# The first layer's first and last rounds written out without the work of missing tiles; weight quantisation moved into the first round

**Profile.** The page is one execution under the profiler, slowest core; times in us unless marked ns, Lnnn a source line. Parts: engine busy times, 40 slices in busy tenths (PEclk is TensorE's granted clock), DMA queues, the critical chain, the costliest instruction groups (busy, mean ns, idle before and its releaser), DMA issues. The chain is left out here.

```text
span 2706.0 us, 60149 instructions
## 1 busy us (share of the span) xinstructions
PE 2466.1 (91%) x21320; PEld 1953.2 (72%) x21320; DVE 1829.6 (68%) x6175; ACT 1322.3 (49%) x2673; POOL 513.2 (19%) x696
## 2 busy tenths in 40 slices
PE   4999999999999999999998378899788988698998
PEld 3888888888878888888887255555456676587776
DVE  5676767676777677676765567877776537454677
ACT  3444544454445444454453256666565653354543
POOL 2000000000000000000000021101156515776451
PEclk9999999999999999999999689999899999899999
DMA  3000000000000000000000100000015673577421
GB/s 97 2 26 26 26 1 26 26 26 20 7 27 27 25 3 26 26 26 1 26 9 5 36 1 9 9 9 9 1 33 149 180 198 94 149 220 214 117 54 29
DMA packets 168143, 135.36 MB, mean 50 GB/s; under 512 B 18784, under 2 KB 157152, under 8 KB 166368
## 3 DMA queue, kind: packets, MB, share of 16 engines
q1 hardware_dynamic: 151600, 105.40, 13.6%
q0 software_dynamic: 12288, 25.19, 3.1%
q10 hardware_dynamic: 4016, 1.38, 0.2%
HBM read 91.80 MB, written 58.98 MB: 56 GB/s over the span
## 5 line engine op out<-in xcount | busy, mean ns | idle before, releaser
L723 PE MATMUL bank<-V,PT 128*128 128x65 f32 x2048 | 255.9, 278 | 0.0
L350 ACT ACTIVATE AOT<-bank 128x512 f32<-128x512 f32 x128 | 77.2, 603 | 359.7 <-PE bank L740 359.7
L1451 DVE TENSOR_REDUCE b_MX<-bank 128x1 f32<-128x512 f32 (+3 forms) x304 | 193.9, 656 | 79.6 <-PE bank L1592 40.8
L723 PEld LDWEIGHTS bank<-V,PT 128*128 128x128 f32 x2048 | 238.2, 191 | 8.8
L332 ACT ACTIVATE tmp<-bank 128x512 f32<-128x512 f32 x264 | 166.9, 655 | 139.9 <-PE bank L681 139.8
L1195 ACT ACTIVATE b_PTb<-bank,b_scal 128x512 f32<-128x512 f32 x288 | 185.8, 689 | 89.1 <-PE bank L1620 47.7
L1110 POOL DMA_INDIRECT b_G<-sorted_out,b_POS x192 | 182.3, 949 | 209.5 <-DMA sorted_out<-b_OB 132.4
L274 POOL TENSOR_TENSOR hlo<-hT,hhi 128x512 fp32r<-128x512 f32 x17 | 27.2, 1599 | 980.7 <-ACTq L323 980.7
L1100 POOL DMA_INDIRECT sorted_in<-b_Y,b_POS x192 | 184.9, 963 | 57.7 <-issue 57.1
L551 DVE TENSOR_TENSOR PT<-bank,mask 128x512 f32<-128x512 f32 x256 | 164.2, 683 | 12.4 <-PE bank L706 12.4
L1226 ACT ACTIVATE b_Pb<-bank,b_nb 128x512 f32<-128x512 f32 x128 | 86.8, 682 | 174.5 <-DVE b_nb L1513 174.5
(11 more groups left out here) (258 smaller groups left out, 6008.5 us busy)
## 6 DMA issues: line engine op xcount, KB each, us to landing
b_WB<-c_leaves SPq DMA_DIRECT2D x288, 97.0 KB
sorted_in<-c_zero SPq DMA_DIRECT2D x96, 192.0 KB, 3.4
b_XB<-sorted_in SPq DMA_DIRECT2D x72, 256.0 KB, 3.3
sorted_out<-b_OB SPq DMA_DIRECT2D x72, 256.0 KB
xl<-L_attn_x SPq DMA_DIRECT2D x17, 256.0 KB, 2.9
x_mid<-xo SPq DMA_DIRECT2D x17, 256.0 KB, 2.0
b_X<-x_mid SPq DMA_DIRECT2D x8, 512.0 KB, 4.2
out<-b_O SPq DMA_DIRECT2D x16, 256.0 KB, 2.7
```

The lines of the kernel that those rows point to most:

```text
L723: ins = pe.matmul(ps[h][:, j * W:(j + 1) * W], PT[:, (2 * p + h) % 4, j, :], V[:, s % 2, 8 * half + 2 * j + h, :], start=False, stop=True, ...
L1451: freed(st, dve.tensor_reduce(mine[:, part, h:h + heads], ps, AX.X, ALU.max))
```

**Timings so far.**

| what | value |
|---|---|
| time of 3 runs | 2714.24 us median (2711.71 to 2717.81) |
| the profiled execution | 2707.75 us, span 2706.0 us, granted clock 0.971 |
| TensorE matmul busy | 2466.1 us, 91% of the span |
| VectorE / ScalarE / GpSimd busy | 1829.6 / 1322.3 / 513.2 us |
| first projection of the first round's tile on TensorE | at 39.43 us |
| small loads of the norms, issued by ScalarE's queue | 14, from 5.59 to 14.54 us |
| five weight loads behind them on the same queue | from 14.57 to 17.49 us |
| exp eviction of a q or k block on ScalarE (the group of 264) | 655 ns each |

**Task.**

```python
def _phi(x):
    return jax.nn.elu(x) + 1.0
# attention of the first layer, per batch, H = 16 heads of 64
Q, K, V = _phi(h @ Wq), _phi(h @ Wk), h @ Wv              # h = layernorm(x, ln1_g, ln1_b)
S, z = jnp.cumsum(KV, axis=2), jnp.cumsum(K, axis=2)      # KV = outer products of K and V per token
out = (jnp.einsum('bhti,bhtij->bhtj', Q, S) / jnp.maximum(jnp.einsum('bhti,bhti->bht', Q, z), 1e-6)) @ Wo
x = x + out
x = x + gelu(layernorm(x, ln2_g, ln2_b) @ Wf1) @ Wf2
# second MLP of the first layer
def ternary_quant(w):
    scale = 1.0 / jnp.clip(jnp.mean(jnp.abs(w)), 1e-05)
    wq = jnp.clip(jnp.round(w * scale), -1.0, 1.0) / scale
    return w + jax.lax.stop_gradient(wq - w)
h = gelu(layer_norm(x, ...) @ ternary_quant(w1).T + b1)
out = layer_norm(h, ...) @ ternary_quant(w2).T + b2
```

**Patch.** Every engine's program of the first layer is put in another order. The first round ("opening") has no tail steps, the last one ("closing") has no query steps, and the loops between run 14 rounds. VectorE's two nested loops become one loop per group of eight rounds. The first token tile, the identity and Wq are loaded first. The split of the projection weights is done in three parts, one for each of Wq, Wk and Wv, between other steps. Sums of absolute values, quantisation and transposes of W1 and W2 become steps of the opening round, and the quantisation's VectorE instructions are woven between others. Five larger weight loads are issued by ScalarE behind the first tile's queries. Buffers are no longer zeroed for the missing tile, and the raw projection weights lie in AOT instead of QT. Bookkeeping of counts is left out here.

```diff
+    QUANTISE = {("sc", 0): [("wsum", 0), ("wsum", 1)], ("sc", 5): [("wT", 0)], ("sc", 7): [("wT", 1)]}
+    opens = [x for st in steps if st[0] not in TAIL for x in QUANTISE.get(st, []) + [st]]
+    closes = [st for st in steps if st[0] not in ("q", "x1T")]
+    ends = [st for st in steps if st[0] in TAIL]
+    paired = {("tr", 2 * NS - 1): ("tr", 2 * NS - 2), ("v", 1, 1): ("v", 1, 0)}
+    first = Groups([("x1T",)] + ahead, [0] * NBANK)
+    opening = Groups(banks_of(opens), first.after(1), same=paired)
+    body = Groups(banks_of(steps), opening.after(1), same=paired, origin=1)
+    closing = Groups(banks_of(closes), body.after(ROUNDS - 2), same=paired)
+    final = Groups(ends, closing.after(1))
...
+        wraw, wquant = [hb[:, n, :] for n in range(2)], [hb[:, 2 + n, :] for n in range(2)]
         wabs = rs[:, 1, 3, 0:4]
-        wqkv_raw = QT[:, :, :].rearrange("p m n -> p (m n)")[:, 0:3 * H * DH].rearrange("p (w n) -> p w n", w=3)
...
+        wqkv_raw = AOT[:, :, :].rearrange("p m n -> p (m n)")[:, 0:3 * H * DH].rearrange("p (w n) -> p w n", w=3)
...
             load_tile(0, 0, 0)
+            sp.dma_start(ident[:, :], t["c_ident"]).then_inc(ident_loaded, 16)
+            for n, name in enumerate(("L0_attn_Wq", "L0_attn_Wk", "L0_attn_Wv")):
+                sp.dma_start(wqkv_raw[:, n, :], t[name]).then_inc(wqkv_loaded[n], 16)
+            for dst, src in ((mask[:, :], t["c_mask"]), (wraw[0].rearrange("p (m d) -> p m d", m=NF), t["L0_ffn_w1"].rearrange("(m p) d -> p m d", p=P)),
+                             (wraw[1], t["L0_ffn_w2"])):
+                sp.dma_start(dst, src).then_inc(w_loaded, 16)
+            clear(0)
+            load_tile(0, 1, 1)
+            clear(1)
             for g in range(NG):
-                with sp.Fori(g == 0, NC) as c:
+                with sp.Fori(2 * (g == 0), NC) as c:
                     load_tile(g, c, g * NC + c)
...
-            pool.memset(AOT[:, :, :], 0.0).then_inc(zeroed, 1)
-            pool.memset(xr[:, :, :], 0.0).then_inc(zeroed, 1)
...
-            pool.wait_ge(zeroed, 4)
-            pool.wait_ge(whi_ready, 1)
-            pool.tensor_tensor(wlo[:, :, :], wqkv_raw, whi[:, :, :].bitcast(F32), ALU.subtract).then_inc(split_w, 1)
+
+            def low_weights(n):
+
+                pool.wait_ge(whi_ready, n + 1)
+                pool.tensor_tensor(wlo[:, n, :], wqkv_raw[:, n, :], whi[:, n, :].bitcast(F32), ALU.subtract).then_inc(split_w, 1)
...
+            low_weights(0)
             low_part(0)
-            with pool.Fori(0, ROUNDS) as i:
+            low_weights(1)
+            low_weights(2)
+            low_part(1)
+            with pool.Fori(1, ROUNDS - 1) as i:
                 sums_of_residuals(body, i)
                 low_part(i + 1)
+            sums_of_residuals(closing, 0)
...
+            def split_weights(n):
+
+                act.wait_ge(wqkv_loaded[n], 16)
+                act.activation(whi[:, n, :], wqkv_raw[:, n, :], ACT.Copy).then_inc(whi_ready, 1)
+
+            norms = ("L0_attn_ln1_g", "L0_attn_ln1_b", "L0_attn_ln2_g", "L0_attn_ln2_b", "L0_ffn_ln1_g", "L0_ffn_ln1_b")
+            for n, name in enumerate(norms):
+                act.dma_start(lng[:, n:n + 1], t[name].rearrange("(p a) -> p a", a=1)).then_inc(ln1_loaded if n < 2 else w2_loaded, 16)
...
-            act.wait_ge(wqkv_loaded, 48)
-            act.activation(whi[:, :, :], wqkv_raw, ACT.Copy).then_inc(whi_ready, 1)
-            act.wait_ge(zeroed, 4)
+            split_weights(0)
...
+                    elif kind == "wsum":
+                        n = st[1]
+                        act.wait_ge(w_loaded, 48)
+                        act.activation(wquant[n], wraw[n], ACT.Abs, accum_out=wabs[:, n:n + 1]).then_inc(wabs_ready, 1)
...
+            act.wait_ge(xn_ready, 1)
+            act.wait_ge(ln1_loaded, 32)
+            act.activation(xs[:, :, :], xl[:, :, :], ACT.Copy).then_inc(x_used, 1)
+            run([("x1T",)], first, 0, None)
+            split_weights(1)
+            run(ahead[:4], first, 0, None)
+            split_weights(2)
+            run(ahead[4:], first, 0, None)
+            act.dma_start(wo[:, :, :], t["L0_attn_Wo"].rearrange("(m p) d -> p m d", p=P)).then_inc(w2_loaded, 16)
+            act.dma_start(wf1[:, :], t["L0_attn_Wf1"]).then_inc(w2_loaded, 16)
+            act.dma_start(wf2[:, :, :], t["L0_attn_Wf2"].rearrange("(m p) d -> p m d", p=P)).then_inc(w2_loaded, 16)
+            act.dma_start(b1r[:, :], t["L0_ffn_b1"].rearrange("(a n) -> a n", a=1).broadcast_to([P, HF])).then_inc(w2_loaded, 16)
+            act.dma_start(b2r[:, :], t["L0_ffn_b2"].rearrange("(a n) -> a n", a=1).broadcast_to([P, D])).then_inc(w2_loaded, 16)
+            run(opens, opening, 0, 0)
             act.wait_ge(w2_loaded, 16 * W2_DMAS)
-            act.wait_ge(xn_ready, 1)
-            act.activation(xs[:, :, :], xl[:, :, :], ACT.Copy).then_inc(x_used, 1)
-            run([("x1T",)] + ahead, first, 0, None)
-            with act.Fori(0, ROUNDS) as i:
+            with act.Fori(1, ROUNDS - 1) as i:
                 run(steps, body, i, i)
-            run([st for st in steps if st[0] in TAIL], final, 0, None)
+            run(closes, closing, 0, ROUNDS - 1)
+            run(ends, final, 0, None)
...
+
+                def quantise():
+                    for j in range(2):
+                        full(("wsum", j))
+                        sc, inv, q = rs[:, 1, 2, 2 * j:2 * j + 1], rs[:, 1, 2, 2 * j + 1:2 * j + 2], wquant[j]
+                        freed(("wsum", j), dve.tensor_scalar(sc, bank[grp.slot[("wsum", j)][0]][:, 0:1], 1.0 / (HF * D), 1e-5, ALU.mult, ALU.max))
+                        written(("wsum", j))
+                        yield
+                        for ins in (lambda: dve.reciprocal(sc, sc), lambda: dve.reciprocal(inv, sc),
+                                    lambda: dve.tensor_scalar(q, wraw[j], sc, 2.0, ALU.mult, ALU.min),
+                                    lambda: dve.tensor_scalar(q, q, -2.0, ROUND, ALU.max, ALU.add),
+                                    lambda: dve.tensor_scalar(q, q, ROUND, 1.0, ALU.subtract, ALU.min),
+                                    lambda: dve.tensor_scalar(q, q, -1.0, inv, ALU.max, ALU.mult),
+                                    lambda: dve.tensor_tensor(q, q, wraw[j], ALU.subtract)):
+                            n = step(ins())
+                            yield
+                            settle(n)
+                        dve.tensor_tensor(q, wraw[j], q, ALU.add).then_inc(wq_ready, 1)
+                        yield
...
                     elif kind == "x1T":
                         finish(1)
+                    elif st == ("wsum", 0):
+                        weaving[0] = quantise()
+                    elif kind == "wT":
+                        finish()
+                        dst = w1T[:, :] if st[1] == 0 else w2T[:, :, :].rearrange("p m d -> p (m d)")
+                        freed(st, dve.tensor_copy(dst, full(st)[:, :]))
...
-                        if p == 0:
+                        if p == 0 and grp is not closing:
                             weaving[1] = next_tile()
...
+            for g in range(NG):
+                if g:
+                    forget(g)
+                with dve.Fori(1 if g == 0 else g * NC, (g + 1) * NC - (g == NG - 1)) as i:
+                    base[0], count[0] = (i - 1) * DVE_ROUND + opening_steps, 0
+                    run(steps, body, i, i, i - 1)
                     assert count[0] == DVE_ROUND, count[0]
-            base[0], count[0] = ROUNDS * DVE_ROUND + setup_steps, 0
-            run([st for st in steps if st[0] in TAIL], final, 0, None, ROUNDS)
+            base[0], count[0] = (ROUNDS - 2) * DVE_ROUND + opening_steps, 0
+            run(closes, closing, 0, ROUNDS - 1, ROUNDS - 2)
+            run(ends, final, 0, None, ROUNDS - 1)
...
+                        if grp in (first, opening) and st[1] == 0 and kind == ("q" if grp is first else "k"):
+                            pe.wait_ge(split_w, 1 + (kind == "k"))
                         ps = take(st)
...
+                        if grp is opening and s + h == 0:
+                            pe.wait_ge(split_w, 3)
...
+                    elif kind == "wsum":
+                        j = st[1]
+                        pe.wait_ge(zeroed, 2)
+                        pe.wait_ge(wabs_ready, j + 1)
+                        ps = take(st)
+                        fill(st, pe.matmul(ps[:, 0:1], ones[:, :], wabs[:, j:j + 1], start=True, stop=True))
+                    elif kind == "wT":
+                        j = st[1]
+                        pe.wait_ge(wq_ready, j + 1)
+                        ps = take(st)
+                        for m in range(NF):
+                            ins = pe.transpose(ps[:, m * P:(m + 1) * P], wquant[j][:, m * P:(m + 1) * P], ident[:, :])
+                        fill(st, ins)
...
             run([("x1T",)] + ahead, first, 0, None, None, 0)
-            for i in range(ROUNDS):
```

(107 more changed lines are left out.)

**Predicted.** TensorE was taken to set the pace in the first layer's rounds (busy 1400.86 of 1405 us), with nothing pipelined before them. Savings of 24 + 15 + 5 = 44 us take 2714 to 2670 us, range 2659 to 2682.

**Effect.** New time over old: 0.9846, so faster.

| what | before | changed |
|---|---|---|
| median of the first runs | 2714.24 us (2711.71 to 2717.81) | 2675.19 us (2667.34 to 2678.2) |
| ratio, with its 95% interval | 1 | 0.9846 [0.9816, 0.9876] |
| on another chip, side by side | 2711.01 us (2704.37 to 2714.78) | 2670.65 us (2669.88 to 2674.1), ratio 0.9859 [0.9842, 0.9877] |
| span of the profiled execution | 2706.0 us | 2673.4 us; 2668.1 us on the other chip |

The account below looks back on a forecast made before the run.

Parts of the forecast that it names:

- 24 us from the start: Before the rounds: TensorE's first projection moves from 39.43 us to near 15 us, minus 24 us.
- 15 us from the first round: First round: matmuls of the missing tile, together 25 us, go and 10 us is given back, minus 15 us.
- 5 us from the last one: Last round: eight query blocks and a set of transposes go, about 6 us less an exposed eviction, minus 5 us.
- The pieces that it named: Start: fourteen small ScalarE loads, about 9 us; first split part about 0.9 us on ScalarE, 2.2 us on GpSimd.
- near 15 us: Start: the expected time of TensorE's first projection, which began at 39.43 us before the change.
- Both terms: Last round, ahead of the last output projection: about 6 us of TensorE work removed, less an exposed eviction (unsized).
- About 25 us of matmuls: First round: output projection 7.4 us, two pairs of MLP products about 3.6 to 3.7 us each, transposes about 3 us.
- 10 us: First round, given back: waits for ScalarE's key blocks, weight loads 2.8 us, absolute values 1.6 us, returning transposes 1.2 us.
- every matmul was taken at the full clock: First layer's rounds: a removed matmul is worth its full length, as long as ScalarE and VectorE keep up.
- Waits that were forecast: First round: TensorE waits for ScalarE, about 1.2 us a key block, and its weight sum behind absolute values, 1.6 us.
- The way to the other side: Middle rounds: changed waits or split vector loop add over 3.5 us each, 49 us in all, about 2719 us; slower 0.03.

**Why the prediction was right, and which term was too large.**

The forecast was faster, 2670 us in a range of 2659 to 2682 us. The first median was 2675.19 us, the one on another chip 2670.65 us. The sum was 24 us from the start, 15 us from the first round and 5 us from the last one, 44 us in all. It is to be compared with 33.8 and 40.6 us, which two traces show up to the first layer's last output projection. That the second median lies within 1 us of 2670 is in part luck: the kernel before ran 3 us faster on that chip too (2711.01 against 2714.24 us).

**Main cause: TensorE's first projection starts earlier.** It moved from 39.43 to 16.04 us, 23.4 of the 33.8 us saved up to the first layer's last output projection (23.9 of 40.6 us in a second trace). The forecast said 24 us. The pieces that it named came as forecast: ScalarE's fourteen small loads held its queue until 9.96 us, the first third of the split took 1.06 us on ScalarE against 0.9, and 2.34 us on GpSimd against 2.2. Two pieces of the chain it did not name, a table load of 1.28 us on ScalarE and the low part of the tokens, 1.25 us on GpSimd; its "near 15 us" left some 3 us for them without saying so.

Undone part by part, the 23.4 us are of three kinds. With the quantisation inside the first round, but tokens loaded last and one split of all weights, the first projection came at 28.82 us: 10.6 us less than 39.43. Of these, 7.4 us stood behind the start of the split, with the second quantisation. The other 3.2 us lie ahead of it, where ScalarE now neither sums absolute values nor issues five weight loads; these were not tried apart from the quantisation. With the loads by need as well, but still one split, it came at 22.36 us: 6.5 us from the loads. With the thirds, at 16.04 us: 6.3 us. The three were taken in this order; another order could share them differently.

**Last round: right.** Without eight query blocks and one set of transposes, the last round took 82.62 instead of 88.02 us, 5.4 us less; 5 us were forecast. Both terms came as forecast: TensorE's busy time fell by 6.1 us (about 6), and it waited 0.69 us for a ScalarE eviction ahead of the last output projection.

**First round: the direction was right, the size too large.** About 25 us of matmuls were to go and 10 us to be given back, for 15 us kept. The round took 92.65 and 86.38 us in two traces of the same program, and 98.17 us before: 5.5 and 11.8 us kept. Nothing in the fourteen middle rounds changed (1238.15 and 1238.09 us, 1237.63 before).

The 10 us given back were enough for the waits. TensorE's idle time in the round grew from 1.88 us to 9.39 and 9.19 us, by 7.5 and 7.3 us; with the 1.2 us of transposes that returned, that is 8.7 and 8.5 us. What was too large is the worth of the removed matmuls. TensorE's busy time was to fall by about 24 us (25 less the 1.2); it fell by 13.0 us in one trace (96.29 to 83.26 us) and 19.1 us in the other (to 77.19 us).

- **The step that was off: every matmul was taken at the full clock.** The granted clock of the round was 1.00 before, and 0.89 and 0.96 in the two traces after. Estimated from these rows (what is missing to 1.00, times the length of the round), that costs 10.2 and 3.5 us. With them the fall of busy time is 23.2 and 22.6 us, and the round would have kept 15.7 and 15.3 us, against the 15 us forecast. Both traces have a fall to 0.57 from 28 to 32 us, behind the wait for ScalarE. They differ from 47 to 66 us, behind waits between 37 and 47 us: there the clock was 0.55 in one trace and 0.91 in the other. The same matmuls took 19.52 us in one and 13.33 us in the other, and these 6.2 us are nearly all of the 6.3 us between the two rounds. At the 1.2 GHz level a group of 16 such matmuls with the values took 3.67 us, at full clock 2.00 us. The Trainium skill, page "TensorE: Matmul & The Clock Gate", Part 1, section "What's actually happening", states that the clock gate lowers the clock of an idle TensorE to 1.2 GHz and lets 2.4 GHz through when it is busy, and that the number of slow matmuls differs from run to run of one kernel. The traces agree with the second point. They agree with the first only in part: the fall came behind waits, but in one trace the lower level then held for about 17 us with TensorE busy throughout.
- **Waits that were forecast, and two that were not.** TensorE waited 2.7 us for ScalarE's evictions of the query blocks (1.84 us before) and 2.2 us at the sums of absolute values, as the forecast had it. Not named were 1.7 us for VectorE's queries ahead of the next output projection, and 2.7 us in front of the first matmuls with the state, for a PSUM bank. The bank held the sum of absolute values of the second weight, and VectorE read it only after quantising the first weight. With both sums read first that wait was gone, but waits of 1.3 and 0.9 us for VectorE's masks and attention outputs stood there instead. From TensorE's sum to the next output projection that kernel took 63.16 and 62.95 us, and the changed kernel 63.22 us. So where the long fall of the clock did not come, the bank cost 0.3 us at most, and two side-by-side medians (2670.65 and 2670.32 us) do not tell the two kernels apart: with the bank free, VectorE was the next that TensorE waited for.

What decides whether the long fall comes is open. Three traces of edits in which the wait of 2.7 us was gone (early reading twice, wait filled with repeated transposes once) had a clock of 1.00 from 47 to 66 us, behind a short fall (0.81 from 38 to 47 us). Of three traces with it, the two of the changed kernel and the one with the old order of loads and one split, two had a fall of 17 us with TensorE busy throughout and one did not. With the new order of loads and one split the wait was 1.11 us (50.78 to 51.90 us), and the clock was 0.66 both from 46 to 51 us and from 51 to 61 us, falls of about 3 and 7 us. That is too few to call the wait its cause.

**The way to the other side did not come.** The forecast's strongest way to end slower needed over 3.5 us more in each middle round; the rounds changed by 0.04 us each (0.5 us over fourteen).

**What to carry to other kernels.**

Where a pipeline is full, removed matmuls are worth their length, as in the last round here. In a round that loses part of its filler they were not: TensorE waited over 7 us more for the engines that feed it (here ScalarE's evictions and VectorE, which now quantises as well), and its clock fell on top, for an estimated 3.5 to 10.2 us. Cost the start by its longest chain, and look at what two engines do beside each other there: order loads by the first need, and cut a one-time preparation so that its first part alone stands in the chain. Where a start of some 100 us decides between versions that differ by less than 10 us, one trace of each is not enough.

**What the runs showed of the hardware.**

**VectorE standing still beside GpSimd.** In the kernel before, the last instruction of the first quantisation took 7.12 us beside GpSimd's one-piece split (6.65 us from 20.45 us on), and an instruction of the same size just ahead of it took 0.69 us (timeline):

```profile
19.81 0.69 DVE L444 TENSOR_TENSOR tmp<-tmp,hb 128x512 f32<-128x512 f32 x1
20.53 7.12 DVE L445 TENSOR_TENSOR tmp<-hb,tmp 128x512 f32<-128x512 f32 x1
```

With the loads in the old order and the quantisation moved, the token norm took that place: 7.46 us for four instructions that took 1.11 us elsewhere. The Trainium skill, page "SBUF — State Buffer", section "Who interferes with whom", states that a VectorE instruction with two SBUF inputs, or one in a two-port mode, is blocked for as long as a GpSimd instruction that reads SBUF holds the port pair that both use. Both rows agree: GpSimd's instruction started first, by 0.08 and 0.03 us, and VectorE went on when its 6.65 and 6.64 us were over. That the token norm's instructions were in a two-port mode no view here shows. So the long GpSimd instruction in these starts cost twice, by its own length and by what it stopped on VectorE.

**The clock differs between executions of one program.** The same instructions with the same waits had a granted clock of 0.55 or 0.91 over 19 us.

**A granted clock of 1.00 does not cover the first matmuls.** The first twelve matmuls of the projections in the changed kernel, from 16.04 us on, start 0.43 us apart (0.59 us behind the first). That is the spacing from 28.4 to 31.4 us, where the clock is 0.57, and later ones are 0.23 us apart; yet the row of this stretch says 1.00. The kernel before shows the same from 39.43 to 44.28 us, so it hardly bears on the comparison. The changed kernel's row:

```profile
16.04:21.32 5.28, 5.28 (x12) 4.12 (x13) 1.81 (x3) 2.72 (x5) 2.30 (x1) 1.00 0.56 185
```
